# Values' projection as its own step, a new order on three engines, and a covariance of three blocks

## The chip, the cores and the metric

The kernel runs on the eight cores of one Trainium2 chip as one program. Each core works alone: no data passes between cores while it runs. The metric is the device time in microseconds of the slowest core. The engines of a core are TensorE (PE in the rows; PEld its weight loads), VectorE (DVE), ScalarE (ACT), GpSimd (POOL) and SyncE (SP), whose queue issues all loads and stores to 16 DMA engines.

## The reference

The input x is 16 items of 1024 channels by 64 x 64 pixels in float32. The result is x plus an attention branch:

```python
fh, fw = (h // PH, w // PW)                                  # 16 x 16 positions
xr = x.reshape(b, c, PH, fh, PW, fw).mean(axis=(3, 5))       # x is _gn(x) here, 32 groups
qkv = jnp.einsum('bchw,oc->bohw', xr, w_qkv)                 # 3 x 256 outputs
q, k, v = jnp.split(qkv, 3, axis=1)                          # to 8 heads of 32
q = _l2norm(q); k = _l2norm(k)
attn = jnp.einsum('bhld,bhmd->bhlm', q, k) * temperature
attn = jax.nn.softmax(attn, axis=-1)
out = jnp.einsum('bhlm,bhmd->bhld', attn, v)
out = jax.image.resize(out, (b, TD, h, w), method='bilinear')
out = jnp.einsum('bchw,oc->bohw', out, w_proj)
mean = out.mean(axis=(0, 2, 3)); var = out.var(axis=(0, 2, 3))   # over all 16 items
out = (out - mean) * jax.lax.rsqrt(var + EPS_BN) * bn_gamma + bn_beta
```

(Lines that only reshape are left out.) The group normalisation needs the mean and variance of each item's channel groups over all pixels; the batch normalisation at the end needs statistics over all 16 items.

## The kernel before

Because of those statistics every core reads all 16 items and computes their attention, and writes only its own two, which it handles last (items 14 and 15 in its own count). An item is eight tiles of 128 channels by 4096 pixels, 2 MB each.

**Stage 1** goes over the 16 items. SyncE loads the tiles in order into five slots; load n waits until VectorE has pooled (`pooled_done`) and ScalarE has squared (`squared`) tile n - 5 (`load`, L271 to L277). Per tile, ScalarE's `square` sums the squares of all pixels, VectorE's `pool_tile` sums the 4 x 4 patches to 256 positions; for tiles 0, 2, 3, 4, 6, 7 GpSimd's `pair_rows` first adds pairs of pixel rows, so VectorE reads half as much. The statistics go in two chunks of four tiles an item: `chunk_sums` (VectorE), means of a chunk (GpSimd, `group_norm`), their group means (TensorE, `group_means`), `chunk_dev` (VectorE), squares (GpSimd), `group_vars` (TensorE), `chunk_var` (VectorE), the power -1/2 and the normalised tiles (GpSimd, L385 to L392). `qkv(b, t)` then multiplies tile t by its rows of the projection weights: queries and keys into banks 0 and 1 (L855), Values into bank 2 (L862). `pool_tile(b, t)` writes the one `pooled` buffer, so it waits for the projection of tile t of the item before (L570).

After the eight tiles, queries and keys are squared (ScalarE), summed to norms (VectorE), rooted (ScalarE), scaled (VectorE), turned (TensorE, `turn_qk`) and copied (ScalarE). The heads go in four rounds of two: `scores` (TensorE), `round_max` (VectorE), `exps` (ScalarE), `turn_e` (TensorE), `copy_e` (VectorE), `mix` (TensorE) with Values. Then `output_copy`, `turn_output`, `normalise`, `position_mean` over all 256 positions, `centre`, `gram_product`, `copy_gram`, `turn_back`, `copy_attention`, `covariance` and `add_cov`: a 256 x 256 covariance summed over items, from which the batch statistics follow. It is made of two blocks of 128 rows by 256 columns; it is symmetric, as the product with the Gram matrix is.

These steps are spread over three stages. In the stage of item b, engines handle the tiles of b, the projections from tile 3 on of item a = b - 1, and the rounds 1 to 3 and the end of item c = b - 2. Each engine's order is written out by hand in one loop over b, with another order for b = 15 and a list for the last two items behind it (ScalarE L494 to L541, VectorE L687 to L776, TensorE L981 to L1087, GpSimd L394 to L403). An engine works its instructions strictly in that order, each with the waits written ahead of it. `keep_warm` are matmuls whose result nobody reads.

**Stage 2**, the output: the loads of tiles 5 to 15 of the core's two items into ten slots wait on SyncE for what still uses that memory (L296 to L305: five of the slots lie over the buffers of stage 1). For each of 16 tiles TensorE projects attention to low resolution (`project`), multiplies by the bilinear weights in bf16 parts (L1135), ScalarE scales and shifts, VectorE adds x, SyncE stores. `bn_products` and `bn_columns` make each tile's scale and shift from the covariance, for one tile ahead of the loop and for two more in each pass of the first four tiles.

## Time and profile before

| what | us |
|---|---|
| median of 2 runs | 1064.72 (1063.27 to 1066.18) |
| profiled execution, whole | 1069.36 |
| its span, slowest core (core 4) | 1067.6 |
| spans of the eight cores | 1047.7 to 1067.6 |
| busy in the span: TensorE, VectorE, ScalarE, GpSimd | 847.3, 755.8, 788.9, 648.7 |
| DMA moved | 330.48 MB, mean 310 GB/s |

The profile is one execution on its slowest core, core 4, taken by the hardware profiler. Busy time is the time in which an engine runs instructions; waits, branches and DMA issues are not in it. The granted clock is TensorE's, as a share of 2.4 GHz; it has two levels, and a mean between them says for how much of a stretch the lower one held. DMA share is the mean busy share of the 16 DMA engines. Shares over the whole span mix stages with different limits.

### The profile page before, as it was taken

How to read it: one execution, taken by the hardware profiler on the slowest of the kernel's cores; microseconds unless marked ns; L12 is line 12 of the kernel's file. 1: busy time of each engine (PE TensorE's matmuls, PEld its weight loads, DVE VectorE, ACT ScalarE, POOL GpSimd, SP SyncE). 2: the span in 40 equal slices, each digit the busy share in tenths (PEclk: the TensorE clock that was granted, in tenths of full speed). 3: DMA queues.
4: the chain of work that ended last, by engine and by line, in shares of the span. 5: the costliest groups of instructions: out<-in, count | busy, mean ns of one | idle time of the engine just before them, and what ended most of it. 6: DMA issues, size and time to landing. Idle time of an engine off the chain costs nothing.

```text
span 1067.6 us, 11801 instructions; the slowest of 8 cores (1047.7 to 1067.6 us)
## 1 busy us (share of the span) xinstructions
PE 847.3 (79%) x3922; PEld 516.3 (48%) x3922; DVE 755.8 (71%) x825; ACT 788.9 (74%) x1062; POOL 648.7 (61%) x647
## 2 busy tenths in 40 slices
PE   0055688889898989898989898989889999999940
PEld 0032445555555545555545455555555657555510
DVE  2155778787877878786979796969786854777740
ACT  0666779797978897888898988888896843478840
POOL 4377767677676768686868686767776510443300
PEclk9667789898999999998989898989997999999975
DMA  9999999999999999999999999999999443699998
GB/s 271 330 333 340 335 339 322 336 327 336 325 336 328 312 332 327 336 317 336 315 332 331 334 334 329 327 332 317 338 337 317 141 150 119 211 303 288 359 351 300
DMA packets 25468, 330.48 MB, mean 310 GB/s; under 512 B 2624, under 2 KB 3648, under 8 KB 5824
## 3 DMA queue, kind: packets, MB, share of 16 engines
q1 hardware_dynamic: 25408, 329.73, 93.2%
q8 instruction: 31, 0.51, 0.2%
q14 instruction: 29, 0.24, 0.1%
HBM read 296.17 MB, written 33.55 MB: 309 GB/s over the span
## 4 chain that ended last, share of the span: by engine, by line
DMA 34%; PE 23%; issue 13%; DVE 11%; POOL 11%; POOLq 2%; SPq 2%; ACT 1%; DVEq 0%; ACTq 0%
DMA slots<-item 34%; POOL slots L355 9%; DVE slots L580 8%; PE ps L1135 7%; PE ps L923 3%; PE ps L911 3%; PE ps L855 2%; PE ps L896 2%; PE ps L1097 2%; SPq L276 2%; DVE slots L642 1%; PE ps L862 1%; DVE slots L816 1%; PE ps L841 1%; PE ps L978 1%
## 5 line engine op out<-in xcount | busy, mean ns | idle before, releaser
L442 ACT ACTIVATE slots<-slots 128x4096 uint8<-128x4096 f32 x128 | 475.0, 3714 | 28.3 <-DMA slots<-item 28.3
L355 POOL TENSOR_TENSOR slots<-slots 128x2048 f32<-128x2048 f32 x95 | 429.2, 4533 | 63.6 <-DMA slots<-item 61.1
L580 DVE TENSOR_REDUCE slots<-slots 128x256 f32<-128x2048 f32 (+1 forms) x128 | 361.7, 2829 | 56.9 <-POOL slots L355 56.9
L855 PE MATMUL ps<-slots 128*128 128x512 f32 x512 | 255.4, 622 | 6.0 <-POOL slots L391 6.0
L467 ACT ACTIVATE slots<-ps,neg_max 128x256 f32<-128x256 f32 x256 | 117.7, 472 | 63.1 <-PE ps L911 36.8
L855 PEld LDWEIGHTS ps<-slots 128*128 128x128 f32 x512 | 94.0, 199 | 95.3 <-issue 79.1
L862 PE MATMUL ps<-slots 128*128 128x256 f32 x512 | 133.0, 383 | 0.0
L862 PEld LDWEIGHTS ps<-slots 128*128 128x128 f32 x512 | 98.7, 193 | 70.1 <-issue 63.3
L642 DVE COPY slots<-ps 128x1024 f32<-128x1024 f32 x64 | 78.1, 1220 | 38.8 <-PE ps L923 30.0
L911 PE MATMUL ps<-con,slots 128*128 128x128 f32 x512 | 84.5, 318 | 26.2 <-DVE slots L642 25.6
L634 DVE TENSOR_REDUCE neg_max<-ps 128x4 f32<-128x1024 f32 x64 | 77.9, 1217 | 22.6 <-PE ps L896 22.4
L816 DVE TENSOR_TENSOR slots<-slots,ps 128x1024 f32<-128x1024 f32 x64 | 77.3, 1219 | 21.9 <-ACT ps L559 19.5
L559 ACT ACTIVATE ps<-ps,bn 128x1024 f32<-128x1024 f32 x64 | 75.3, 1177 | 22.9 <-PE ps L1135 17.6
L923 PE MATMUL ps<-slots 128*32 128x256 f32 x512 | 90.7, 487 | 1.6 <-DVE slots L642 1.4
L911 PEld LDWEIGHTS ps<-con,slots 128*128 128x128 f32 x512 | 65.8, 160 | 50.4 <-issue 49.1
L896 PE MATMUL ps<-slots 32*128 32x256 f32 x512 | 76.3, 417 | 16.1 <-ACT slots L467 16.1
L391 POOL TENSOR_SCALAR slots<-slots,gs 128x256 f32<-128x256 f32 x128 | 69.7, 557 | 6.0 <-issue 6.0
L448 ACT ACTIVATE slots<-ps 128x512 f32<-128x512 f32 x32 | 19.0, 596 | 70.8 <-PE ps L855 70.8
L896 PEld LDWEIGHTS ps<-slots 32*128 32x128 f32 x512 | 45.7, 192 | 36.4 <-ACT slots L467 21.7
L379 POOL TENSOR_TENSOR gs<-gs 128x4 f32<-128x4 f32 (+1 forms) x33 | 6.5, 198 | 92.6 <-DVE gs L592 91.3
L385 POOL TENSOR_TENSOR gs<-gs,minus_half 128x4 f32<-128x4 f32 (+1 forms) x33 | 32.9, 998 | 47.7 <-DVE gs L598 47.7
L1135 PE MATMUL ps<-up,low 128*128 128x512 bf16 x264 | 60.1, 379 | 0.1
(100 smaller groups left out, 947.1 us busy)
## 6 DMA issues: line engine op xcount, KB each, us to landing
slots<-item SPq DMA_DIRECT2D x139, 2048.0 KB, 20.5
out<-slots SPq DMA_DIRECT2D x14, 2048.0 KB, 29.0
out<-slots SPq DMA_DIRECT2D x8, 512.0 KB, 20.3
slots<-w_qkv_t SPq DMA_DIRECT2D x1, 3072.0 KB, 27.8
wp_n<-w_proj SPq DMA_DIRECT2D x1, 1024.0 KB, 23.3
con<-tables SPq DMA_DIRECT2D x1, 460.0 KB, 4.8
```

The costliest lines, as they stand in the source:

```text
L355: pool.tensor_tensor(paired_rows[m % 2].rearrange("p (a r w) -> p a r w", r=2, w=W), rows[:, :, 0:2, :], rows[:, :, 2:4, :], ALU.add)\
L442: act.activation(junk[:, n % 2, :], slots[:, s, :], ACT.Square, bias=slots[:, s, 0:1], scale=-1.0, accum_out=sumsq[:, b % 2, t:t + 1]).the ...
L467: last = act.activation(e_sb[:, u, lc, :], bank(score_bank(a, k) + u)[:, lc * POS:(lc + 1) * POS], ACT.Exp, bias=neg_max[:, k % 2, u * LC ...
L580: dve.tensor_reduce(dst, src, AX.XY, ALU.add).then_inc(pooled_done, 1)
L642: dve.tensor_copy(e_t_flat, bank(5, 2)).then_inc(e_copied, 1)
L816: dve.tensor_tensor(part, part, bank(2 * u, 2), ALU.add).then_inc(added, 1)
L855: last = pe.matmul(bank(lc), lhsT=pooled[:, t, lc * P:(lc + 1) * P], rhs=w_t[:, t, 0:2 * TD], start=(t == 0), stop=(t == TILES - 1), skip_ ...
L862: last = pe.matmul(bank(2)[:, lc * TD:(lc + 1) * TD], lhsT=pooled[:, t, lc * P:(lc + 1) * P], rhs=w_t[:, t, 2 * TD:3 * TD], start=(t == 0 ...
L896: last = pe.matmul(bank(score_bank(a, k) + u)[:, lc * POS:(lc + 1) * POS], lhsT=q_all[rows, cc, lc * P:(lc + 1) * P], rhs=k_all[rows, cc, ...
L911: last = pe.transpose(bank(5 + u)[:, mc * POS + lc * P:mc * POS + (lc + 1) * P], e_sb[:, u, lc, mc * P:(mc + 1) * P], ident)
L923: last = pe.matmul(bank(7)[r:r + DH, cc * POS:(cc + 1) * POS], lhsT=v_sb[:, mc, hd * DH:(hd + 1) * DH], rhs=e_t[:, u, mc, :], start=(mc == 0),
L1135: last = pe.matmul(bank(blk), lhsT=low_parts(i)[part][:, w * P:(w + 1) * P], rhs=up[:, blk * 8:(blk + 1) * 8, :], start=(part == 0), stop= ...
```

## The change

Values' projection leaves `qkv` and becomes `project_v`, with semaphores of its own (`v_done`, `v_copied`); queries and keys are `project_qk`. TensorE, VectorE and ScalarE get new orders for items 0 to 14; the old order for the last stage and the list behind it stay in content, with Values ahead of queries and keys for tiles 0 and 7 of the last items and one new small VectorE instruction (`double_mixed`). GpSimd's `group_norm` is cut into three functions that are called one after the other in the order of before. The mean over positions is taken over the first 64 positions (the Gram matrix is centred itself). The covariance keeps three 128 x 128 blocks, (0,0), (0,1) and (1,1); the mixed block is doubled at the end, by `double_mixed` for 15 items and in the last `add_cov` for the last one. The products for the statistics read the blocks accordingly.

```diff
+NEAR = 64
+VALUES_FIRST = (0, TILES - 1)
+COUNTED = TILES - 1
...
-        cov = sb("cov", [P, CC, TD + 1 + B])
+        EXTRA = 1 + B
+        cov = sb("cov", [P, 3, P + EXTRA])
+        cov_flat = cov[:, :, :].rearrange("p k n -> p (k n)")
+        cov_rows = (cov_flat[:, 0:TD + EXTRA], cov_flat[:, TD + EXTRA:TD + 2 * EXTRA + P])
...
-            sp.wait_ge(qkv_done, B * TILES)
+            sp.wait_ge(qk_done, B * LC)
...
-            pool.memset(ones[:, :], 1.0 / POS).then_inc(set_up, 1)
+            pool.memset(ones[:, :], 1.0 / NEAR).then_inc(set_up, 1)
...
-            for b in range(B):
+            for b in range(B - 1):
                 a, c = b - 1, b - 2
                 square(b, 0)
                 if c >= 0:
...
                     exps(c, 3)
                 square(b, 2)
                 square(b, 3)
+                square(b, 4)
                 if a >= 0:
                     square_qk(a)
-                if a < B - 2:
-                    square(b, 4)
-                if a >= 0:
                     root_norms(a)
-                if a == B - 2:
-                    square(b, 4)
                 if c >= 0:
                     copy_gram(c)
                     copy_attention(c)
...
                 if a >= 0:
                     copy_qk(a)
                 square(b, 6)
-                if 0 <= a < B - 2:
+                if a >= 0:
                     exps(a, 0)
                 square(b, 7)
-                if 0 <= a < B - 2:
+                if a >= 0:
                     exps(a, 1)
-            a, c = B - 1, B - 2
-            exps(c, 0)
-            exps(c, 1)
...
-                wait(dve, qkv_done, n - TILES + 1)
+                if t < COUNTED:
+                    wait(dve, qkv_done, (b - 1) * COUNTED + t + 1)
+                else:
+                    wait(dve, qk_done, b * LC)
...
-                dve.wait_ge(qkv_done, (a + 1) * TILES)
-                dve.tensor_copy(v_sb, bank(2).rearrange("p (l n) -> p l n", l=LC))
+                dve.wait_ge(v_done, a + 1)
+                dve.tensor_copy(v_sb, bank(2).rearrange("p (l n) -> p l n", l=LC)).then_inc(v_copied, 1)
...
-                dve.tensor_tensor(cov[:, :, 0:TD], cov[:, :, 0:TD],
-                                  bank(cov_bank(c)).rearrange("p (c n) -> p c n", c=CC), ALU.add)\
-                    .then_inc(cov_added, 1)
+                blocks = bank(cov_bank(c))[:, 0:3 * P].rearrange("p (k n) -> p k n", k=3)
+                if c < B - 1:
+                    dve.tensor_tensor(cov[:, :, 0:P], cov[:, :, 0:P], blocks, ALU.add)\
+                        .then_inc(cov_added, 1)
+                else:
+                    dve.scalar_tensor_tensor(cov[:, 1, 0:P], blocks[:, 1, :], 2.0, cov[:, 1, 0:P],
+                                             ALU.mult, ALU.add)
+                    dve.tensor_tensor(cov[:, 0:3:2, 0:P], cov[:, 0:3:2, 0:P], blocks[:, 0:3:2, :],
+                                      ALU.add).then_inc(cov_added, 1)
+
+            def double_mixed():
+
+                dve.tensor_scalar(cov[:, 1, 0:P], cov[:, 1, 0:P], 2.0, None, ALU.mult)
...
-            for b in range(B):
+            for b in range(B - 1):
                 a, c = b - 1, b - 2
                 if c >= 0:
                     round_max(c, 1)
+                    copy_e(c, 0)
                 pool_tile(b, 0)
-                if c >= 0:
-                    copy_e(c, 0)
+                if a >= 0:
+                    chunk_dev(a, 1)
+                if c >= 0:
                     round_max(c, 2)
-                if a >= 0:
-                    chunk_dev(a, 1)
-                if c >= 0:
                     copy_e(c, 1)
                 if a >= 0:
                     chunk_var(a, 1)
...
                     round_max(c, 3)
                     copy_e(c, 2)
                 pool_tile(b, 1)
+                if c >= 0:
+                    copy_e(c, 3)
                 pool_tile(b, 2)
-                if c >= 0:
-                    copy_e(c, 3)
                 pool_tile(b, 3)
+                chunk_sums(b, 0)
                 if c >= 0:
                     output_copy(c)
-                chunk_sums(b, 0)
-                if b < B - 1:
-                    if c >= 0:
-                        normalise(c)
-                    chunk_dev(b, 0)
-                    if a >= 0:
-                        norms_qk(a)
-                        copy_v(a)
-                    if c >= 0:
-                        centre(c)
-                    chunk_var(b, 0)
-                    pool_tile(b, 4)
-                    if a >= 0:
-                        scale_qk(a)
-                    if c >= 0:
-                        add_cov(c)
-                    pool_tile(b, 5)
-                else:
+                chunk_dev(b, 0)
+                if c >= 0:
+                    normalise(c)
+                chunk_var(b, 0)
+                if a >= 0:
+                    copy_v(a)
                     norms_qk(a)
-                    normalise(c)
-                    chunk_dev(b, 0)
-                    copy_v(a)
-                    chunk_var(b, 0)
+                if c >= 0:
+                    centre(c)
+                if a >= 0:
                     scale_qk(a)
-                    centre(c)
-                    pool_tile(b, 4)
-                    pool_tile(b, 5)
+                pool_tile(b, 4)
+                if c >= 0:
                     add_cov(c)
-                    chunk_sums(b, 1)
-                    chunk_dev(b, 1)
-                    chunk_var(b, 1)
+                pool_tile(b, 5)
                 if a >= 0:
                     round_max(a, 0)
                 pool_tile(b, 6)
                 pool_tile(b, 7)
-                chunk_sums(b, len(chunks(b)) - 1)
...
+            copy_e(b, 3)
+            output_copy(b)
+            double_mixed()
+            normalise(b)
+            centre(b)
             batch_means()
-            add_cov(a)
...
-            def qkv(b, t):
+            def project_qk(b, t):
                 pe.wait_ge(xn_ready, b * TILES + t + 1)
                 if t == 0:
                     if b == 0:
...
                                      skip_group_check=True)
                     if t == TILES - 1:
                         last.then_inc(qk_done, 1)
+                if t == 0:
+                    last.then_inc(qkv_done, 1)
+
+            def project_v(b, t):
+                pe.wait_ge(xn_ready, b * TILES + t + 1)
+                if t == 0:
+                    if b == 0:
+                        pe.wait_ge(w_landed, 16)
+                    wait(pe, v_copied, b)
                 for lc in range(LC):
                     last = pe.matmul(bank(2)[:, lc * TD:(lc + 1) * TD],
                                      lhsT=pooled[:, t, lc * P:(lc + 1) * P],
                                      rhs=w_t[:, t, 2 * TD:3 * TD], start=(t == 0 and lc == 0),
                                      stop=(t == TILES - 1), skip_group_check=True)
-                last.then_inc(qkv_done, 1)
+                if t == TILES - 1:
+                    last.then_inc(v_done, 1)
+                if t not in VALUES_FIRST:
+                    last.then_inc(qkv_done, 1)
...
             def position_mean(c):
                 pe.wait_ge(normed, c + 1)
-                for lc in range(LC):
-                    last = pe.matmul(bank(mean_bank(c))[:, 0:TD], lhsT=ones[:, :], rhs=a_t[:, lc, :],
-                                     start=(lc == 0), stop=(lc == LC - 1), skip_group_check=True)
-                last.then_inc(at_mean, 1)
+                pe.matmul(bank(mean_bank(c))[:, 0:TD], lhsT=ones[0:NEAR, :], rhs=a_t[0:NEAR, 0, :],
+                          start=True, stop=True, skip_group_check=True).then_inc(at_mean, 1)
...
-                        last = pe.matmul(bank(cov_bank(c))[:, cc * TD:(cc + 1) * TD],
-                                         lhsT=a_c[:, lc, cc * P:(cc + 1) * P], rhs=g_sb[:, lc, :],
+                        last = pe.matmul(bank(cov_bank(c))[:, cc * TD:TD + cc * P],
+                                         lhsT=a_c[:, lc, cc * P:(cc + 1) * P],
+                                         rhs=g_sb[:, lc, cc * P:TD],
                                          start=(lc == 0), stop=(lc == LC - 1), skip_group_check=True)
                 last.then_inc(cov_done, 1)
...
-            for b in range(B):
+            for b in range(B - 1):
                 a, c = b - 1, b - 2
                 if c >= 0:
                     scores(c, 1)
                     turn_e(c, 0)
                 if a >= 0:
-                    qkv(a, 3)
+                    project_qk(a, 3)
+                if c >= 0:
+                    mix(c, 0)
+                if a >= 0:
+                    group_means(a, 1)
                 if c >= 0:
                     scores(c, 2)
                     turn_e(c, 1)
-                    mix(c, 0)
-                if a >= 0:
-                    group_means(a, 1)
+                if a >= 0:
+                    project_v(a, 3)
                     group_vars(a, 1)
-                if c >= 0:
+                    group_sums_read(a, 1)
+                if c >= 0:
+                    mix(c, 1)
                     scores(c, 3)
                     turn_e(c, 2)
-                    group_sums_read(a, 1)
-                    mix(c, 1)
-                if a >= 0:
-                    qkv(a, 4)
-                    qkv(a, 5)
+                if a >= 0:
+                    project_qk(a, 4)
                 if c >= 0:
                     mix(c, 2)
+                if a >= 0:
+                    project_v(a, 4)
+                if c >= 0:
                     turn_e(c, 3)
                 if a >= 0:
-                    qkv(a, 6)
+                    project_qk(a, 5)
+                    project_qk(a, 6)
+                    project_v(a, 5)
                 if c >= 0:
                     mix(c, 3)
                 if a >= 0:
-                    qkv(a, 7)
+                    project_v(a, 6)
+                    project_v(a, 7)
                 if c >= 0:
                     turn_output(c)
                 group_means(b, 0)
+                if a >= 0:
+                    project_qk(a, 7)
+                group_vars(b, 0)
                 if c >= 0:
                     position_mean(c)
-                    if b < B - 1:
-                        gram_product(c)
-                group_vars(b, 0)
-                if c >= 0:
-                    if b == B - 1:
-                        gram_product(c)
+                    gram_product(c)
                     turn_back(c)
-                    if b < B - 1:
-                        covariance(c)
-                if 0 <= a < B - 2:
+                project_v(b, 0)
+                if c >= 0:
+                    covariance(c)
+                if a >= 0:
                     turn_qk(a)
-                qkv(b, 0)
-                if 0 <= a < B - 2:
+                project_qk(b, 0)
+                if a >= 0:
                     scores(a, 0)
-                if b < B - 1:
-                    qkv(b, 1)
-                    qkv(b, 2)
+                project_qk(b, 1)
+                project_qk(b, 2)
+                project_v(b, 1)
+                project_v(b, 2)
...
+            project_v(b, 7)
+            project_qk(b, 7)
...
-                        last = pe.matmul(bank(n)[:, 0:TD + 1 + B], lhsT=wp_t[:, cc, o * P:(o + 1) * P],
-                                         rhs=cov[:, cc, :], start=(cc == 0), stop=(cc == CC - 1))
+                        last = pe.matmul(bank(n)[:, cc * P:TD + EXTRA],
+                                         lhsT=wp_t[:, cc, o * P:(o + 1) * P], rhs=cov_rows[cc],
+                                         start=(cc == 0), stop=(cc == CC - 1), skip_group_check=True)
                     last.then_inc(bn_product, 1)
```

## Rows read from the trace of the kernel before

**Rows 1.** The page, span in 40 equal slices: GB/s that DMA moved.

```profile
GB/s 271 330 333 340 335 339 322 336 327 336 325 336 328 312 332 327 336 317 336 315 332 331 334 334 329 327 332 317 338 337 317 141 150 119 211 303 288 359 351 300
```

**Rows 2.** Stretches, core 4: length, five engines' busy us (instructions), granted clock, DMA share, GB/s.

```profile
71.20:122.40 51.20, 27.47 (x81) 16.34 (x81) 29.32 (x29) 33.51 (x21) 37.34 (x36) 0.73 1.00 336
122.40:788.00 665.60, 584.00 (x2662) 356.40 (x2659) 537.77 (x560) 563.81 (x781) 484.83 (x469) 0.93 0.99 329
...
995.00:1015.00 20.00, 20.00 (x108) 10.96 (x107) 14.44 (x13) 16.53 (x19) 7.88 (x10) 1.00 1.00 358
```

**Rows 3.** Stretches, core 6: two neighbouring stages.

```profile
584.20:632.40 48.20, 43.23 (x206) 26.79 (x205) 41.23 (x44) 43.23 (x61) 37.34 (x37) 0.96 1.00 338
632.40:682.80 50.40, 45.65 (x206) 28.00 (x205) 41.19 (x43) 43.25 (x61) 37.28 (x37) 0.90 1.00 341
```

**Rows 4.** Cores: span and mean granted clock.

```profile
core 4: 1067.6 us, clock 0.899
...
core 6: 1049.7 us, clock 0.902
```

**Rows 5.** Source line L276, core 4: loads from issue to landing.

```profile
DMA to landing us min/median/max: 12.0/20.9/32.2
```

**Rows 6.** Chain of waits, one stage of core 4: start, us, what.

```profile
641.10 4.54 POOL slots L355
...
654.43 2.01 PE ps L896 x8
656.44 1.90 PE ps L911 x8
658.34 1.89 PE ps L923 x8
...
671.60 20.62 DMA slots<-item
```

**Rows 7.** Timeline, GpSimd and TensorE in that stage: start, us, instruction, wait before it.

```profile
653.10 0.20 POOL L379 TENSOR_TENSOR gs<-gs 128x4 f32<-128x4 f32 x1 [5.87 <-DVE gs L592]
...
640.75 1.13 PE L896 MATMUL ps<-slots 32*128 32x256 f32 x8
...
671.13 1.98 PE L855 MATMUL ps<-slots 128*128 128x512 f32 x4
...
674.25 0.28 PE L835 MATMUL ps<-gs,con 128*128 128x4 f32 x2
```

**Rows 8.** Stretch of 2.5 us, core 4, same columns as rows 2.

```profile
655.00:657.50 2.50, 2.50 (x14) 1.76 (x11) 1.01 (x1) 1.16 (x2) 2.10 (x5) 0.50 0.97 318
```

**Rows 9.** Waits, ScalarE, 122.4 to 788 us: who, for whom; total, times, longest.

```profile
ACT slots L448 <- PE ps L855: 64.1, 26, 5.0
ACT slots L467 <- PE ps L911: 23.3, 21, 2.3
ACT slots L467 <- DVE neg_max L634: 13.7, 18, 1.9
```

**Rows 10.** Groups by line and shape: busy us, mean ns, idle before and releaser.

```profile
L442 ACT ACTIVATE slots<-slots 128x4096 uint8<-128x4096 f32 x128 | 475.0, 3714 | 28.3 <-DMA slots<-item 28.3
...
L580 DVE TENSOR_REDUCE slots<-slots 128x256 f32<-128x2048 f32 x95 | 216.6, 2280 | 56.9 <-POOL slots L355 56.9
...
L467 ACT ACTIVATE slots<-ps,neg_max 128x256 f32<-128x256 f32 x256 | 117.7, 472 | 63.1 <-PE ps L911 36.8 <-DVE neg_max L634 26.1
...
L642 DVE COPY slots<-ps 128x1024 f32<-128x1024 f32 x64 | 78.1, 1220 | 38.8 <-PE ps L923 30.0 <-PE ps L911 8.7
```

**Rows 11.** Chain of waits, end of stage 1.

```profile
867.45 0.86 PE ps L862 x4
...
883.37 0.86 PE ps L940 x4
...
892.13 1.73 PE ps L969 x8
...
908.19 1.12 PE ps L1108 x4
```

272 lines of the change are left out of this document (194 added, 78 removed).

## The prediction

> **What bounds the kernel now.** I read the page's slices first. In the thirty slices behind the first DMA moves 312 to 340 GB/s; then come four at 119 to 211, while the last two items' attention is finished, then the output stage [rows 1]. Two readings are possible: transfers set the pace, or a loop of engines does and DMA only just keeps up. The stretches of one stage (51.2 us on core 4; an item is 16.78 MB) say more. In the second stage, where TensorE, VectorE and ScalarE still have little more than half their work, only the loads can hold things up, and core 4 gets 336 GB/s at DMA share 1.00; over the thirteen full stages behind it, 329 at 0.99 [rows 2]. Core 6 gets 338 and 341 in neighbouring stages of 48.2 and 50.4 us [rows 3]. So the slow core loses some transfer. The two cores end 17.9 us apart [rows 4], and the slowest is the time. A load of core 4 lands 12.0 us after its issue at the least, 20.9 at the median [rows 5]: at 6.4 us a tile the queue falls under two loads at times. I take that for the loss.
>
> The chain of waits shows where it comes from [rows 6]. From the start of GpSimd's pair sum of tile 0 (641.10) to the end of VectorE's sum of tile 3 (671.60) 30.5 us pass, then 20.6 of a load, and the ring closes after 51.2. In the 30.5 stand 5.9 us in which GpSimd waits for VectorE's deviations [rows 7]: chunk_dev waits for the group means on TensorE, queued behind mix(c, 0), which waits for copy_e(c, 0), queued on VectorE behind pool_tile(b, 0). Then scores, turn_e and mix take 2.01, 1.90 and 1.89 us [rows 6]; scores took 1.13 at 640.75 [rows 7]. The granted clock there is 0.50, which is 1.2 of 2.4 GHz [rows 8], and before the fall TensorE worked in short pieces with waits. ScalarE, busy 563.8 of 665.6 us [rows 2], waits for engines only: 64.1 us for the queries and keys of tile 7 and 37.0 in the exponentials, 7.8 a stage; no load keeps it waiting [rows 9].
>
> **The change, part by part.** *Early stage (all three orders).* copy_e(c, 0) goes ahead of pool_tile(b, 0), mix(c, 0) and the group means ahead of scores(c, 2), and tile 3's two projections are parted around turn_e(c, 1). I laid the new orders out with the trace's durations, in us from the landing of tile 0. GpSimd: pair sum to 4.6 [rows 6], five statistics to 6.2. VectorE: pool_tile(b, 0), 2.3 [rows 10], to 6.9, and chunk_dev at 7.0, since mix(c, 0) and the means are done by then: a wait of 0.9 instead of 5.9. TensorE, at full clock: scores(c, 2) from 5.5, when exps(c, 1) ends as now; turn_e(c, 1) and Values 3 to 8.4, and there the variance product, which now comes at 12.8. ScalarE: square(b, 0), 3.9 with its read, to 9.3, exps(c, 2), four of 0.45, to 11.0 [rows 10]; scores(c, 3) ends at 12.1, now 15.4. VectorE: the maximum and copy_e(c, 2), 1.2 each, to 14.5; pool_tile(b, 1), 4.4, to 18.9; copy_e(c, 3) to 20.1, pool_tile(b, 2) to 22.4; pool_tile(b, 3) ends at 26.1, by then held by its own tile (landing at 19.2, pair sum 4.5, sum 2.3). Against 30.5 that takes 4.4 off the ring: 46.8 us. If the clock falls as now, the three pieces keep 2.9 of it and the gain is 1.5; if another order holds them, it is 0 or a loss (last rival). I take 4.4: the new order puts a projection between the short pieces every few microseconds.
>
> *Middle stage.* Queries and keys 7 go behind turn_output and the means of (b, chunk 0): from 671.13 to 674.5 [rows 7], 3.4 us later. In return square(b, 4), 3.9, goes ahead of square_qk and fills most of the 4.9 us a stage that ScalarE waits there [rows 9], and root_norms waits for VectorE's norms with no square to hide them, some 1.5. 3.4 - 3.9 + 1.5 = +1.0 on ScalarE's way to copy_gram, which the earlier start pays. Bounds: -0.5 (norms hidden) to +3.4 (the square hides nothing).
>
> *Values apart.* No matmul is added; each half loads its weights already. project_v(b, 0) newly waits for copy_v, with covariance, turn_qk and everything after them behind it on TensorE. copy_v follows chunk_var on VectorE, and the normalised tile that the step needs anyway follows chunk_var by some 3 us, so it costs nothing; without that cover, at most one copy, under 1.2 [rows 10]. pool_tile's counts come in the same order. GpSimd's order is the old one written out, and SP's wait for slots 6 and 7 stands for the same last projection: 0.
>
> *Smaller products.* position_mean is one matmul of 64 rows instead of two: half of 0.86 us. covariance loses a quarter of its columns, up to 0.43 of 1.73; a statistics product 0.2 of 1.12 [rows 11]. In full stages this is slack, TensorE being free for 12% [rows 2]. At the end TensorE is the chain, so two means, two covariances and one product count: -0.9 - 0.8 - 0.2 = -1.9. Against it, in the last two items Values 7 now precede queries and keys 7, and square_qk, norms and turn_qk wait 0.86 [rows 11] for that: +1.7, or 0 where another wait covers it. Net -0.2, bounds -1.9 to +1.7. The last add_cov in two instructions and double_mixed have no row; a 1024-wide copy takes 1.2 [rows 10], so each lies between 0 and 0.6. I take 0: the add runs beside warm-up matmuls, double_mixed while VectorE waits for the turned output; uncovered, both would add 1.2. The smaller memset lies beside the first loads.
>
> **The sum.** A ring of 46.8 us is shorter than an item's transfer, so transfers set the stage: 49.9 us at 336 GB/s [rows 2]. What takes 665.6 us at 329 takes 651.7 at 336: -13.9, and about -0.6 in the part of the next item that still loads. With the end: -14.7. The profiled execution took 1069.36 us (1067.6 of span and 1.8 around it) and stands 4.6 above the median of the runs, 1063.27 to 1066.18; from the median, 1064.72 - 14.7 = **1050**. At 333 GB/s it would be 1056, at 340 1043: the forecast's own range. Core 6, already at 338 to 341, gains little and ends at 1049.7 [rows 3, 4], so the slowest core cannot go far below that by catching up.
>
> The full queue reads 336 GB/s [rows 2]. The Trainium skill, "DMA: Bandwidth & Descriptors", Specifications, gives about 358 GB/s as a core's share of the memory. An estimate by that page: 46.9 us an item, and some 1010 in all; no reading stretch here shows it.
>
> **The rivals.** *Faster reads* (0.20). Loads asked for earlier keep the queue deeper, and reads pass 336. For it: core 6's 341 [rows 3], and core 4's 358 in the output stage, where stores mix in [rows 2]. Against: 336 at share 1.00 where the queue is full anyway. At 341, 665.6 us become 642.2: 1041 (0.18); at 358 they become 611.7, about what the ring allows: 1011 (0.02). The Trainium skill's page named above speaks for the second; the trace has such a rate only with stores among the loads.
>
> *Nothing moves* (0.19). The cores share the memory, and what one asks for earlier, others lose; the orders do what they say off the path. For it: core 4's share is 0.99, so a hundredth at most is idle [rows 2]. Against: a ring that closes through the engines [rows 6]. 1060 to 1067, say 1064.
>
> *TensorE's clock falls in the middle, and ScalarE's way through it becomes the bound* (0.07). Between Values 7 and queries and keys 7 TensorE has only turn_output and a tiny product that waits for GpSimd's means, which stand behind the pair sum of tile 4. If the clock falls to 1.2 GHz there, ten microseconds at 88% busy [rows 2] take 8.8 longer, and square_qk, copy_qk and the next exponentials follow one another on ScalarE's queue. Up to 4.4 us a stage it eats the gain; from 6.0 on the kernel is 2% slower (1.6 x 13 = 21). At 8.8 it is 4.4 x 13 = 57 us if every stage has it; core 6's neighbours have 0.96 and 0.90 of clock [rows 3], so I count half the stages: 1093. For it: the clock falls today after short pieces with waits [rows 8]. Against: the stretch at issue is at full clock now, with queries and keys 7 in 1.98 us [rows 7]. The Trainium skill, "TensorE: Matmul & The Clock Gate", Part 4, says that transposes do not count as busy for the clock as products do. By that rule turn_output would not hold it; the trace agrees in so far as turn_e runs at 1.90 us in the slow stretch [rows 6].
>
> **How the numbers follow.** Forecast 0.54, faster reads 0.20, nothing moves 0.19, clock 0.07. Two per cent, about what a measurement of this kernel can tell from no change, lies at 1043.4 and 1086.0. Faster: 0.20 and 0.02 from the forecast's lower edge, 0.22. Slower: 0.07. Within: 0.71. The range leaves out the clock case and the lower half of faster reads: 1036 to 1067.
>
> **What would show it.** Right: about 336 GB/s at share 1.00 on all cores through the full stages, cores within 10 us of each other, no landing under 15 us, GpSimd's wait for chunk_dev near 1 us, ScalarE waiting for landings again, granted clock 0.97. Wrong: the waits gone but a stage of 51 us (nothing moves); 340 and over on all cores (faster reads); a clock under 0.90 with square_qk waiting over 6 us (clock); or a longer way from the last load's issue to the first output.

## The result and the profile after

The changed kernel takes **1055.25 us**, the median of 11 runs (1052.96 to 1057.63), against 1066.23 for the kernel before beside it: a ratio of 0.9902, 95% interval 0.9886 to 0.9918. The forecast was 1050 in 1036 to 1067. The ratios here and below leave out executions in which the cores of one die ran longer than the others at a lower clock. The profiled execution took 1059.54 us.

The page of the changed kernel, its slowest core: GB/s in 40 equal slices, and the shares of the chain of waits by engine.

```profile
GB/s 271 329 333 331 338 332 331 332 340 337 330 332 335 338 325 342 333 334 329 332 331 338 335 336 333 335 334 337 340 339 321 129 162 98 248 280 300 350 353 297
...
DMA 32%; PE 22%; ACT 17%; POOL 10%; issue 9%; DVE 5%; POOLq 1%; DVEq 0%; SPq 0%; ACTq 0%
```

The spans of the cores that answer to [rows 4].

```profile
core 4: 1057.8 us, clock 0.913
...
core 6: 1046.7 us, clock 0.926
```

Core 4 gains 9.8 us, core 6 gains 3.0, and the cores now lie within 12.7 us (1045.1 to 1057.8) instead of 19.9. Stretches of core 4, columns as in [rows 2]: the thirteen full stages, then three neighbouring ones.

```profile
122.40:788.00 665.60, 580.05 (x2676) 355.82 (x2675) 540.48 (x567) 575.24 (x794) 496.92 (x471) 0.93 1.00 334
...
627.00:678.30 51.30, 45.04 (x204) 27.55 (x202) 40.58 (x43) 43.22 (x61) 37.23 (x37) 0.90 1.00 335
678.30:727.50 49.20, 44.02 (x213) 27.25 (x212) 40.58 (x44) 44.93 (x61) 36.92 (x37) 0.97 0.99 332
727.50:775.20 47.70, 42.28 (x203) 26.33 (x203) 40.74 (x44) 43.35 (x61) 37.34 (x37) 0.96 1.00 338
```

The core reads 334 GB/s where it read 329, and its DMA share is 1.00; the eight cores read 334 to 337 where they read 329 to 337. But the stages are still of several lengths, and the long one has the lower clock. Where that clock is lost shows in slices of 2.5 us of the same core, same columns:

```profile
665.00:667.50 2.50, 1.14 (x3) 0.93 (x4) 0.52 (x2) 0.25 (x2) 1.90 (x6) 0.57 0.99 341
667.50:670.00 2.50, 2.50 (x4) 1.01 (x3) 0.24 (x1) 0.60 (x1) 0.67 (x4) 0.50 1.03 347
...
672.50:675.00 2.50, 2.50 (x7) 1.98 (x6) 2.27 (x7) 0.23 (x2) 2.32 (x5) 0.50 1.07 364
675.00:677.50 2.50, 2.50 (x14) 2.11 (x13) 2.50 (x3) 1.81 (x6) 2.50 (x2) 0.88 0.96 321
```

From 640 to 665 every such slice has 1.00. So the fall to 0.50 that stood in the early part of the stage [rows 8] has left it and now stands in the middle. The timeline of TensorE and GpSimd there (start, us, instruction, wait before it):

```profile
643.44 0.20 POOL L389 TENSOR_TENSOR gs<-gs 128x4 f32<-128x4 f32 x1 [1.23 <-DVE gs L645]
...
663.75 0.66 PE L1027 MATMUL ps<-con,o_sb 128*128 128x128 f32 x4 [1.44 <-DVE o_sb L699]
666.36 0.59 PE L917 MATMUL ps<-gs,con 128*128 128x4 f32 x2 [1.95 <-POOL gs L373]
666.81 3.76 PE L937 MATMUL ps<-slots 128*128 128x512 f32 x4
...
671.87 3.78 PE L1041 MATMUL ps<-a_t,con 128*128 128x256 f32 x8
```

GpSimd waits 1.23 us for the deviations instead of 5.87 [rows 7]. In return TensorE waits twice around the turn of the output, and the queries and keys of tile 7 that follow take 3.76 us instead of 1.98 [rows 7]. The chain of waits in that stage (start, us, what) runs through it:

```profile
640.99 20.44 DMA slots<-item
...
661.50 4.52 POOL slots L363
...
666.95 3.62 PE ps L937 x4
...
671.94 3.73 PE ps L1041 x8
675.68 0.50 ACT slots L515
...
688.61 2.26 ACT slots L479
...
692.37 19.30 DMA slots<-item
```

It closes after 51.4 us (640.99 to 692.37), about as long as the one in [rows 6]. It goes from the load of tile 4 over GpSimd's pair sum to TensorE's slow stretch, then over ScalarE's queue to a square, and from the slot that this frees back to a load. Some 20 us of it are a load on its way while the DMA share is 1.00, so this chain shows the order of the waits; that the engines in it set the pace it does not show.

How much this decides can be read over all cores. A stage is counted from one covariance addition on VectorE to the next, twelve to a core. The time at the lower clock is worked out from the granted clock of the slices of 2.5 us, (1 - clock) x 2 x 2.5 us, summed over a stage; in these three profiles the full stages have no clock but 1.00 and 0.50.

| time at the lower clock, us | before: stages, mean us | after: stages, mean us | after with spare products (below) |
|---|---|---|---|
| under 3 | 0 | 0 | 51, 48.79 |
| 3 to 5 | 42, 48.24 | 33, 48.59 | 13, 49.68 |
| 5 to 9 | 22, 50.94 | 28, 50.93 | 30, 51.03 |
| 9 to 12 | 14, 51.43 | 31, 50.86 | 2, 52.57 |
| over 12 | 18, 54.00 | 4, 53.18 | 0 |
| all 96 | 50.40 | 50.20 | 49.69 |

The mean stage gained 0.2 us. Most of the stages of 54 us went, and the cores became alike: their twelve stages took 595 to 613 us in all and now take 599 to 606. The slowest core, core 4, had no stage of 54 us, but eleven of 50.6 to 51.8 in a row; now it has short ones too.

The length of one stage is not what the loads allow, though. These are the same stages by length, with what DMA moved in them (GB/s, DMA share, from the same traces). The last two columns are two kernels of the experiments below, on one chip: the changed kernel once more, and the changed kernel with the early part in the old order.

| length of the stage, us | before | after | changed, once more | early part old |
|---|---|---|---|---|
| under 50 | 335.5, 1.000 | 334.9, 0.998 | 336.3, 0.999 | 337.9, 1.000 |
| 50 to 52 | 333.0, 0.995 | 335.6, 0.998 | 336.8, 0.999 | 334.7, 0.994 |
| over 52 | 327.9, 0.979 | 335.2, 0.994 | 335.5, 1.001 | 329.8, 0.982 |

Before, the long stages lost transfer. In the changed kernel DMA moves about the same in stages of any length: a stage of 50 to 52 us moves 17.1 MB and one under 50 only 16.3, so a long stage has done part of the next one's loading. With the early part put back the loss is back, and that also in the stages without a clock of 0.81, which some cores of this chip have: 338, 335 and 328 GB/s. Two neighbouring stages of that kernel's slowest core:

```profile
324.10:372.38 48.28, 42.38 (x204) 26.00 (x203) 40.82 (x44) 43.41 (x61) 36.43 (x37) 0.96 1.00 337
372.38:426.24 53.86, 45.79 (x204) 28.06 (x203) 40.92 (x44) 43.51 (x61) 38.44 (x37) 0.87 0.96 315
```

Nor is it shown that the fall comes first. In the 33 stages of the changed kernel with less than 5 us of it, TensorE had waited 0.45 us for GpSimd's means, which stand behind the landing of tile 4; in the 63 others it had waited 1.4 to 1.5. So a long fall goes with a late landing. Which of the two brings the other no run isolates.

### The profile page after: what moved, and what is told of

It reads as the page before. It is cut to its first block, busy times and chain, and to the rows that moved or that the text cites. A ratio compares the mean times of both kernels' runs of the same rounds, so it can differ in the third digit from the quotient of the medians.

```text
span 1057.8 us, 11756 instructions; the slowest of 8 cores (1045.1 to 1057.8 us)
## 1 busy us (share of the span) xinstructions
PE 831.5 (79%) x3890; PEld 508.6 (48%) x3890; DVE 747.9 (71%) x827; ACT 789.6 (75%) x1062; POOL 651.8 (62%) x647
## 4 chain that ended last, share of the span: by engine, by line
DMA 32%; PE 22%; ACT 17%; POOL 10%; issue 9%; DVE 5%; POOLq 1%; DVEq 0%; SPq 0%; ACTq 0%
DMA slots<-item 30%; ACT slots L479 10%; POOL slots L363 9%; PE ps L1276 6%; PE ps L937 4%; PE ps L1041 3%; ACT slots L507 2%; DMA wp_n<-w_proj 2%; DVE slots L633 2%; PE ps L1237 2%; ACT L507 1%; DVE slots L898 1%; PE ps L1033 1%; PE ps L1017 1%; ACT att L522 1%
## 5 line engine op out<-in xcount | busy, mean ns | idle before, releaser
L937 PE MATMUL ps<-slots 128*128 128x512 f32 x512 | 264.3, 652 | 2.9 <-POOL slots L405 2.9
L990 PE MATMUL ps<-slots 32*128 32x256 f32 x512 | 74.1, 407 | 25.1 <-ACT slots L507 13.9
L1017 PE MATMUL ps<-slots 128*32 128x256 f32 x512 | 69.8, 392 | 22.2 <-DVE slots L695 14.8
L1005 PE MATMUL ps<-con,slots 128*128 128x128 f32 x512 | 72.5, 287 | 2.1 <-DVE slots L695 1.5
L1005 PEld LDWEIGHTS ps<-con,slots 128*128 128x128 f32 x512 | 58.8, 146 | 21.6 <-issue 18.7
L917 PE MATMUL ps<-gs,con 128*128 128x4 f32 (+1 forms) x66 | 15.1, 299 | 61.8 <-POOL gs L373 61.8
```

The costliest lines, as they stand in the source:

```text
L937: last = pe.matmul(bank(lc), lhsT=pooled[:, t, lc * P:(lc + 1) * P], rhs=w_t[:, t, 0:2 * TD], start=(t == 0), stop=(t == TILES - 1), skip_ ...
L990: last = pe.matmul(bank(score_bank(a, k) + u)[:, lc * POS:(lc + 1) * POS], lhsT=q_all[rows, cc, lc * P:(lc + 1) * P], rhs=k_all[rows, cc, ...
L1005: last = pe.transpose(bank(5 + u)[:, mc * POS + lc * P:mc * POS + (lc + 1) * P], e_sb[:, u, lc, mc * P:(mc + 1) * P], ident)
L1017: last = pe.matmul(bank(7)[r:r + DH, cc * POS:(cc + 1) * POS], lhsT=v_sb[:, mc, hd * DH:(hd + 1) * DH], rhs=e_t[:, u, mc, :], start=(mc == 0),
```

## The experiments

The runs come from three chips, four on each. On the chip of the first four TensorE's granted clock stood at 0.81 on most cores for much of the time (the kernel before took 1108.47 us there), so those times are compared with nothing outside their batch. Ratios are to the kernel before beside them.

The first batch asked which of three theories holds: **A**, transfers set the full stages and the fall of the clock is hidden beside them; **B**, a loop through the middle of the stage and ScalarE still sets them; **C**, the square of tile 4 ahead of square_qk, filling ScalarE's wait, gave the gain. From the second on B is sharpened to **F** (a stage takes about 48 us and what the fall costs, wherever it stands) and A is called **T**.

**Spare products in the middle** (once in each of two batches).

```diff
                 if c >= 0:
+                    keep_warm(3, 6)
                     turn_output(c)
+                    keep_warm(4, 6)
                 group_means(b, 0)
```

> The changed kernel with seven warm-up matmuls in each full stage, three ahead of the turned output and four behind it, in the place where TensorE waits and its clock falls to 0.50. Theory A (transfers set the full stages; the clock's fall now lies beside them): granted clock 1.00 through the middle of a stage, queries and keys 7 in 1.9 us a tile instead of 3.8, but 335 to 337 GB/s as before and a time within 4 us of the changed kernel, ratio to the kernel before 0.987 to 0.993. Rival B (the ring from the pair sum of tile 4 through TensorE's slow stretch and ScalarE's queue still sets the stage): 4 us off the ring, 340 GB/s and more, ratio 0.975 to 0.983.

> Seven groups of six spare products (their results unused) around the step that turns the output, in every full stage; run once more beside the changed kernel. Theory F: no fall in the middle, stages of 47.7 us as on the core that had the full clock in the first run: 12 x 2.5 = 30 us below the changed kernel, about 1025; should the granted clock be held at 0.81 instead, 52 us a stage and 1073. Theory T: transfers set the stage, 1055 or up to 10 us above it, since TensorE has more to do.

The edit adds seven products, not seven groups of six: the 6 in it is a bank. In the first batch 1073.04 us, ratio 0.9692 (0.9632 to 0.9752). In the second, ratio 0.9815 (0.9759 to 0.9870), median 1046.92 us, where the changed kernel beside it has 0.9941: the best version found, ahead of both kernels there. F expected 1025 there and T 1055 to 1065. Its thirteen full stages on the slowest core, and then, on core 2, a stage with the fall and one without:

```profile
122.40:788.00 665.60, 597.60 (x2873) 380.65 (x2871) 544.64 (x573) 581.12 (x812) 496.11 (x475) 0.97 1.00 338
...
217.90:268.90 51.00, 46.53 (x218) 29.82 (x217) 40.99 (x45) 43.39 (x61) 37.75 (x37) 0.93 1.00 342
268.90:316.90 48.00, 43.72 (x218) 27.65 (x217) 40.60 (x44) 43.39 (x61) 37.10 (x37) 1.00 1.00 339
```

The direction is F's: with the fall gone from half of the stages, these are the short ones (last column of the first table). The size is not: the eight cores read 338 to 340 GB/s at share 1.00, in the stage of 51 us as in that of 48, which makes 49.5 us for an item of 16.78 MB at 339, and the chain of waits is 38% DMA. So there is a bound by transfers, but at 339 and not at 335. Why the same share moves more here, no run shows. The slowest core of the changed kernel beside it reads 334, this one 338: 665.6 x 334 / 338 = 657.7, which is 7.9 of the 9.0 us between the two medians.

In the first batch this kernel had the longest median of the four. Of its 96 stages there, 34 stand at 0.81 nearly from end to end; each lasts 52.0 us, and TensorE is busy for almost all of it. The 15 at full clock without a fall take 48.05 in the mean. One of the 34, on the slowest core:

```profile
522.02:574.03 52.01, 51.76 (x218) 32.47 (x217) 41.00 (x44) 43.45 (x61) 37.48 (x37) 0.81 0.99 338
```

At 0.81, then, TensorE's own row sets the stage, and the spare products lengthen it: without them the changed kernel has three such stages in the second batch, of 50.3 us in the mean.

**Middle part in the old order.**

```diff
                 square(b, 3)
+                if a >= 0:
+                    square_qk(a)
                 square(b, 4)
                 if a >= 0:
-                    square_qk(a)
                     root_norms(a)
...
                     project_v(a, 7)
+                    project_qk(a, 7)
                 if c >= 0:
                     turn_output(c)
                 group_means(b, 0)
-                if a >= 0:
-                    project_qk(a, 7)
...
```

VectorE's middle list and the place of `project_v(b, 0)` go back with it.

> The changed kernel with the middle of a full stage in the old order on TensorE, VectorE and ScalarE (queries and keys 7 ahead of the turned output, squares of queries and keys ahead of the square of tile 4); early part and smaller products stay. Theory A (the early part alone moves the loads): ratio 0.987 to 0.994, no clock at 0.50 behind the turned output. Rival C (the square of tile 4 that fills ScalarE's wait is what gave the gain): ratio 0.997 to 1.002.

> Middle part of the stage in the old order on TensorE, VectorE and ScalarE, the early part as changed; run once more beside the changed kernel. Theory F: no piece of TensorE's work waits twice in a row in the middle, the fall is shorter (one slice of 2.5 us), stages 46 to 50 us, mean 48.5, so 12 x 1.7 = 20 us below the changed kernel, about 1035. Theory T: transfers at 335 GB/s as in the changed kernel, 1055 within 3 us.

In the first batch 1065.39 us, ratio 0.9614 (0.9553 to 0.9674); in the second 0.9977 (0.9932 to 1.0022), no different from the kernel before. F's 1035 missed by far. A stage of its slowest core in the second batch:

```profile
270.50:321.90 51.40, 49.01 (x204) 29.41 (x203) 41.57 (x45) 43.27 (x61) 37.55 (x37) 0.81 1.00 336
```

There is no 0.50 in it; the clock stands at 0.81 in nearly all slices, as it does on this core for 320 of the 665.6 us, and TensorE is busy for 49.0 of 51.4 us: at 0.81 its own row of work is nearly as long as the stage. F as written knew only the fall.

**Early part in the old order.**

```diff
                     round_max(c, 1)
+                pool_tile(b, 0)
+                if c >= 0:
                     copy_e(c, 0)
-                pool_tile(b, 0)
+                    round_max(c, 2)
...
                     project_qk(a, 3)
-                if c >= 0:
-                    mix(c, 0)
-                if a >= 0:
-                    group_means(a, 1)
+                    project_v(a, 3)
                 if c >= 0:
                     scores(c, 2)
                     turn_e(c, 1)
-                if a >= 0:
-                    project_v(a, 3)
+                    mix(c, 0)
+                if a >= 0:
+                    group_means(a, 1)
...
```

The projections of tiles 4 and 5 and the later mixtures go back with it.

> The changed kernel with the early part of a full stage in the old order on TensorE and VectorE (copy_e of round 0 behind the pooling of tile 0, mix of round 0 and the group means behind the second turn); middle and smaller products stay. Theory A: the gain goes, ratio 0.996 to 1.004, GpSimd's wait for the deviations near 6 us a stage, 329 to 333 GB/s on the slow cores. Rival C: ratio 0.988 to 0.993. With the clock falling twice a stage it could also be slower than before, up to 1.01.

> Early part of the stage in the old order on TensorE and VectorE, the middle part as changed; run once more beside the changed kernel. Theory F: in the two cores that kept the full clock in the first run of this kernel the fall stood in the early part and lasted some 2.5 us, and stages of 47.9 to 48.5 us were 8 of 12; mean 48.9, so 12 x 1.3 = 16 us below the changed kernel, about 1040 where that gives 1055. Theory T, by which the early order gave the gain: 4.4 us longer ring, back at the kernel before, 1064.

In the first batch 1069.76 us, ratio 0.9674 (0.9616 to 0.9733); in the second 0.9966 (0.9930 to 1.0002), between the changed kernel and the kernel before: not F's 1040, and near T's 1064. Its long stages lose transfer as those of the kernel before do (second table). In the first batch two cores of this kernel kept the full clock for most of the time, and their stages of 47.9 to 48.5 us had made me expect 1040; in the second batch the stages reach 53.9 us again, with a mean of 50.14, and the fall is back in the early part.

**The changed kernel itself** beside these:

> The changed kernel as it is, on the chip of the next three. Theory F (the fall of TensorE's clock): a stage lasts about 48 us plus what the fall to 0.50 in its middle costs; 0.990 of the kernel before, stages of 48 to 54 us with a mean near 50.2. Theory T (transfers set the stages): 0.990 too, with stages alike on all cores.

The ratio is 0.9941 (0.9892 to 0.9990), median 1055.95: again about 1056 us, with the kernel before near 1062 by that ratio. Means over the eight cores of the runs behind the ratios (mean, its standard error): kernel before 1053.5 (0.7), changed 1048.8 (0.5), early part old 1052.7 (0.9), middle part old 1053.3 (0.9), spare products 1041.5 (0.4). On that mean either half undone takes the gain back almost whole. On the slowest core the intervals of the ratios overlap.

Two things limit this. The clock was not the same: in the profiles 0.81 held for some 150 us or more of the full stages on two cores of the changed kernel and on six with either half undone. On the cores without it twelve stages take 597.9 us in the mean with the changed kernel, 600.7 with the early part old and 602.0 with the middle old, on two cores each. And on the chip of the first batch the same two kernels are 3.3 and 3.9% faster than the kernel before. So that the early order pays only together with the middle one holds for the chip of the second batch at most.

**A quarter of the squares** (the variance of the group statistics is taken from the first 1024 of each channel's 4096 pixels).

```diff
-                act.activation(junk[:, n % 2, :], slots[:, s, :], ACT.Square, bias=slots[:, s, 0:1],
+                act.activation(junk[:, n % 2, 0:UNIT], slots[:, s, 0:UNIT], ACT.Square, bias=slots[:, s, 0:1],
...
```

GpSimd divides these sums by 1024 (`UNIT`) instead of 4096 (`PIX`).

> The changed kernel with ScalarE squaring a quarter of each tile's pixels (three quarters of the sum of squares are left out): 2.7 us less for each of 8 tiles, some 22 us of ScalarE's 44 a stage. Theory A: loads alone set the stage, 335 to 338 GB/s at share 1.00, and the time is 0 to 6 us below the changed kernel, ratio 0.984 to 0.991. Rival B (a ring through ScalarE): more than 340 GB/s and a time under 1042, ratio under 0.977.

1050.07 us, ratio 0.9491 (0.9440 to 0.9542), the shortest of its batch. Two stages of core 4:

```profile
467.30:515.40 48.10, 43.46 (x212) 26.93 (x211) 40.67 (x44) 23.89 (x62) 36.62 (x37) 0.96 0.99 341
660.90:713.40 52.50, 46.31 (x195) 28.45 (x194) 41.01 (x45) 22.42 (x59) 38.39 (x37) 0.84 1.00 340
```

ScalarE is busy for 22 to 24 us of a stage, and the long stage is there all the same, with the clock at 0.84 instead of 0.96. So ScalarE's queue carries the loop in the changed kernel, but its own work does not make the stage long. It is not without effect either: the eight cores read 340 to 344 GB/s, and ratio and rate are those that were named for B. The changed kernel was not run on this chip, so neither B nor C is decided by this.

**Spare products in both places**, in the changed kernel and, in the early part alone, in the kernel before. The early product is one of 240 columns.

```diff
                     project_qk(a, 3)
                 if c >= 0:
+                    spare_early(6)
                     mix(c, 0)
```

> The seven groups of spare products in the middle of the stage and, besides, six spare products ahead of the first mixture, where TensorE waits 1.6 to 2.3 us for VectorE's copy. Theory F (a stage costs about 48 us plus what the clock's fall takes, wherever it stands): with the middle filled alone the fall came back in the early part in 30 of 96 stages (51.0 us against 48.8); filled in both places it goes from these too, mean 49.0 instead of 49.7 us a stage, 12 x 0.7 = 8 us below the middle alone, about 1039 where that gave 1047. Theory T (transfers set the stages): no faster than the middle alone, 1047 or, for TensorE's longer row, up to 5 us above.

```diff
                     qkv(a, 3)
                 if c >= 0:
+                    spare_early(3)
                     scores(c, 2)
+                    spare_early(5)
                     turn_e(c, 1)
```

> The kernel before with eight spare products in its early part, three ahead of the third scores and five ahead of the turn after them, where TensorE waited 1.17 and 1.44 us before the fall. Theory F: the fall of 5 to 15 us that 54 of 96 stages had goes; stages of 48.2 us instead of a mean of 50.4, 12 x 2.2 = 26 us below the kernel before on the same chip, and below the changed kernel; if the wait for GpSimd of 1.0 us alone still brings the fall, half of it, 13 us. Theory T: the kernel before within 3 us.

Both are slower than the kernel before: ratios 1.0171 (1.0131 to 1.0210) and 1.0421 (1.0367 to 1.0475). Neither theory forecast that. The first kernel, slowest core: share of the chain by engine, one stage, and the spare products in it.

```profile
PE 59%; ACT 13%; DVE 6%; issue 5%; DMA 5%; POOL 5%; SPq 2%; POOLq 1%; DVEq 0%; ACTq 0%
```

```profile
480.10:531.90 51.80, 50.64 (x229) 32.95 (x228) 40.86 (x45) 43.47 (x61) 37.40 (x37) 0.89 0.99 329
```

```profile
493.79 3.13 PE L1070 MATMUL ps<-wp_t 128*128 128x240 f32 x12
```

No slice of its full stages has 0.50, but the middle and the early part have 0.81, TensorE is busy for 50.6 of 51.8 us, and the chain is TensorE. Six spare products are twelve instructions and 3.13 us, for a wait of 1.6 to 2.3: I had sized them by half. The kernel with the spare products in the middle alone was not run on this chip, so what the early six cost by themselves is not parted from what the chip does. In the kernel before with spare products, GpSimd on core 2 waits for the deviations for 9.10 us, where [rows 7] has 5.87:

```profile
461.63 0.20 POOL L379 TENSOR_TENSOR gs<-gs 128x4 f32<-128x4 f32 x1 [9.10 <-DVE gs L592]
```

The spare products stand ahead of the scores, turn and means that GpSimd waits for, and lengthen the very loop that they were to shorten by some 3 us a stage.

**Both parts in the old order**, the smaller products and the last stages as changed (the two edits above together).

> Both parts of the full stage in the old order on TensorE, VectorE and ScalarE, with the smaller products (three covariance blocks, mean of 64 positions) and the last stages as changed. Theory F: stages as in the kernel before, mean 50.4 us, slowest core the longest; only the last stages' 3 us are gained: the kernel before less 2 to 4 us. Rival: the smaller products alone bring most of the change's gain, 8 to 10 us below the kernel before.

Ratio 0.9997 (0.9974 to 1.0020), median 1055.86. The interval reaches from 2.7 us less to 2.1 us more: the rival's 8 to 10 are excluded, and of F's 2 to 4 all but the lower end. Without the orders the change brings nothing that could be measured. The changed kernel was not run on this chip.

**Queries and keys 7 ahead of Values 7 in the last two items**, with the spare products in both places.

```diff
+            project_qk(a, 7)
             project_v(a, 7)
-            project_qk(a, 7)
...
```

The same goes for item b, and two waits for the last projection change with it.

> As the first of these, and in the last two items the queries and keys of tile 7 ahead of its Values, so that the chain behind the last landing has one product fewer. By the prediction's tail term 1.7 us less between VectorE's start on the last tile and the first projection (55.4 us on every undisturbed core with the changed kernel, so 53.7); rival: 55.4 as before, as another chain sets the first projection.

Ratio 1.0126 (1.0092 to 1.0161). What counts is the way from VectorE's start on the last tile to the first projection, at full clock: without the swap (core 3), then with it (core 2), each as a timeline.

```profile
838.01 0.14 DVE L626 COPY first<-slots 128x1 f32<-128x1 f32 x1
...
893.38 1.50 PE L1246 MATMUL ps<-wp_t,att 128*128 128x128 f32 x12
```

```profile
851.57 0.14 DVE L628 COPY first<-slots 128x1 f32<-128x1 f32 x1
...
906.32 1.50 PE L1248 MATMUL ps<-wp_t,att 128*128 128x128 f32 x12
```

55.37 and 54.75 us: the order of the two costs 0.6, not 1.7.

## Why the prediction was right, and where it was not

*The early loop.* Right. GpSimd's wait was forecast at 0.9 us and is 1.23; VectorE's sum of tile 3 was forecast to end 26.1 us after the landing of tile 0 and ends 26.4 us after the start of tile 0's pair sum (635.42 to 661.85), where it took 30.5; the scores there run at full clock; the loop through tile 0 is gone from the chain shown. The lines behind the 26.4:

```profile
635.42 4.54 POOL L363 TENSOR_TENSOR slots<-slots 128x2048 f32<-128x2048 f32 x1 [1.01 <-DVE slots L633]
...
659.57 2.28 DVE L633 TENSOR_REDUCE slots<-slots 128x256 f32<-128x2048 f32 x1
```

*The middle at +1.0 us.* This step failed. It took queries and keys 7 at 1.98 us, the clock being full today; they take 3.76 in the stage shown and over 3 us in 90 of the 96 stages, and the Gram product after them 3.78. The mechanism is that of the third rival, priced at 1093 with half the stages: 63 of the 96 stages have 5 us or more of the fall, yet the time did not rise, as DMA moves as much in these stages as in the others. The rival's price of 8.8 us a stage does not fit: the 63 are some 2.5 us longer than the rest, and the mean stage is no longer than before. That square(b, 4) would fill most of ScalarE's 4.9 us a stage failed too: 54.0 of the 64.1 us [rows 9] are left. Waits of ScalarE and GpSimd in the changed kernel, 122.4 to 788 us (for whom; total, times, longest):

```profile
POOL slots L363 <- DMA slots<-item: 45.4, 34, 2.7
```

```profile
ACT slots L485 <- PE ps L937: 54.0, 26, 3.7
ACT slots L515 <- PE ps L1041: 12.4, 6, 2.4
ACT slots L479 <- DMA slots<-item: 8.1, 7, 2.4
```

The waits for landings are back, as forecast, and most of them stand in the stages with 5 us or more of the fall: over all cores GpSimd waits 3.8 to 5.1 us a stage for landings in these, and 1.2 in the others.

The Trainium skill's page "TensorE: Matmul & The Clock Gate", Part 4, was cited for turn_output not holding the clock as a product does. The trace agrees in so far as the fall begins behind it (0.57 in the slice at 665); the two waits of 1.44 and 1.95 us stand there as well, and no run parts the two.

*"A ring of 46.8 us is shorter than an item's transfer, so transfers set the stage."* The mechanism holds: with the early order the loads no longer lose share in long stages, and with the early part old they do (second table). The size was missed. Core 4 reads 334 GB/s and not 336. From its 17th tile to its last, where the sum has -14.5 us (-13.9 and -0.6), it gained 12.1. It starts the 17th tile 3.6 us later than before (135.4 for 131.8 us), in stages that still have little to do and for which the sum has nothing; what costs that is open. With -1.3 at the end these make the -9.8 of the span, where the sum had -14.7. And 334 is no ceiling of the transfers, as I took 336 to be: with spare products the same kernel reads 338 to 340. The Trainium skill's 358 GB/s ("DMA: Bandwidth & Descriptors", Specifications) no run's full stages show; 344, on two cores of the kernel with a quarter of the squares, is the most.

*The end.* Forecast -0.2. From VectorE's start on the last tile to the first projection core 4 took 56.7 us before (847.39 to 904.10) and now takes 55.4:

```profile
838.86 0.14 DVE L626 COPY first<-slots 128x1 f32<-128x1 f32 x1
...
894.24 1.50 PE L1237 MATMUL ps<-wp_t,att 128*128 128x128 f32 x12
```

But its clock was 0.995 there before. On the three cores with full clock, the way was 55.6 before; core 3:

```profile
832.70 0.14 DVE L573 COPY first<-slots 128x1 f32<-128x1 f32 x1
...
888.30 1.50 PE L1097 MATMUL ps<-wp_t,att 128*128 128x128 f32 x12
```

So at equal clock it is the forecast -0.2, and that is luck: the order of Values 7 was sized at 1.7 and costs 0.6 where it was undone, so the smaller products can have brought only some 0.8 of their 1.9. The other 1.1 us of core 4 are the clock.

*What would show it.* DMA share 1.00 on all cores and waits on landings: seen. Cores within 10 us: 12.7. Granted clock 0.97: 0.93, the sign that the falls had moved and not gone. No landing under 15 us: the shortest is 12.1 still, the median 19.8, with the share at 1.00; so landings of 12 us alone do not mean the loss for which the prediction took those of [rows 5].

*Open.* What makes 335 GB/s of a full share in one kernel and 339 in another. Whether the late landing brings the long fall or the fall the late landing. Why either half of the change alone gains 3 to 4% on the chip of the first batch and next to nothing on that of the second. An early filler of the wait's own length was not tried.

## What to carry to other kernels

When a stage's length jumps between a few values, lay TensorE's granted clock and the DMA rate beside it, stage by stage. Here stages with 5 us or more at 0.50 were 2 to 6 us longer than the others, which looked like a bound by the clock, and forecasts added up from single stages missed by 20 us and more; in the changed kernel the long stages moved their share of bytes and the next ones were shorter. In the kernel before the long stages also moved less per microsecond, and there time was lost. A new order here did not remove the fall but moved it to the next pair of waits, so cost the pieces behind every such pair at the lower clock, not at today's. Spare products are worth trying where the engine has room, but size them by a row of theirs, at the clock that the chip grants, and never place them ahead of something that another engine waits for.

## What the runs showed of the hardware

A granted clock of 0.81, steady over many slices, was new to me. In the first run of the kernel with the early part old, at the same time, cores 5 and 6 (columns as before):

```profile
650.00:660.00 10.00, 8.88 (x45) 6.02 (x40) 7.71 (x15) 5.87 (x9) 7.70 (x15) 1.00 1.00 341
```

```profile
650.00:660.00 10.00, 10.00 (x37) 5.14 (x37) 9.04 (x8) 10.00 (x5) 10.00 (x3) 0.81 1.02 337
```

It is no mixture of the two levels, 1.2 and 2.4 GHz, so a mean below 1.00 does not always say for how much of a stretch the lower one held: four products of queries and keys take 2.27 to 2.39 us on core 6, and 1.88 on core 4, which has 1.00. The Trainium skill's page "TensorE: Matmul & The Clock Gate", Part 1, knows it as a limit on peak current that takes the whole die to 13/16 of the clock. The fraction agrees; the die does not: cores 4 and 5 stand at 1.00 while 6 and 7, of the same die, stand at 0.81. It goes by pairs of cores also elsewhere: with the spare products in both places cores 0 and 1 have it for 394 of the 665.6 us of full stages, 2 and 3 for 288, 4 and 5 for 321, 6 and 7 for 307. What it does to a choice made on another chip is the surprise. Seven spare products gave 9 us on one chip, in whose profile no core had 0.81 in its full stages. On another, where every core had it for 288 us or more, they and six more took 1.7% longer than the kernel before; and on that of the first batch, in the stages at 0.81, TensorE's row with them was the whole stage.
